# Neighbour rows added to m by the gather itself, in the h stage and the last stage of a graph kernel

**Trace summary.** How to read it: one execution, slowest core, us unless ns; L and a number is a source line. 1 busy time by engine, 2 the same in 40 slices (tenths; PEclk the granted TensorE clock), 3 DMA queues, 4 the chain that set the end, 5 groups by cost and what they waited for, 6 DMA issues and landing times. The chain is left out here.

```text
span 1217.0 us, 15604 instructions
## 1 busy us (share of the span) xinstructions
PE 1042.3 (86%) x4756; PEld 799.0 (66%) x4756; DVE 777.3 (64%) x1801; ACT 544.6 (45%) x914; POOL 795.3 (65%) x767
## 2 busy tenths in 40 slices
PE   4699898966289999996699979999799899999884
PEld 2487676745268888872477757777577666766663
DVE  7666666638466666642577855555477666688874
ACT  3455555722134444431344534343344445566652
POOL 6268878736777756455866656665665575588883
PEclk9799999988589999996799989999899999999998
DMA  8422222120233353215654322232343576656682
GB/s 266 155 77 66 77 77 77 44 49 17 68 55 104 96 156 122 88 58 164 200 163 153 130 73 92 78 96 73 113 136 123 165 239 232 218 172 215 211 281 89
DMA packets 91702, 154.28 MB, mean 127 GB/s; under 512 B 36562, under 2 KB 36812, under 8 KB 91370
## 3 DMA queue, kind: packets, MB, share of 16 engines
q0 software_dynamic: 37200, 79.00, 22.2%
q1 hardware_dynamic: 53056, 71.79, 17.8%
q10 hardware_dynamic: 1364, 2.50, 0.8%
HBM read 102.07 MB, written 67.95 MB: 140 GB/s over the span
## 5 line engine op out<-in xcount | busy, mean ns | idle before, releaser
L190 PE MATMUL n_mm<-w_slot_hi,n_hi 128*128 128x512 f32 (+2 forms) x276 | 114.9, 416 | 1.1 <-DVE n_lo L2191 1.1
L1586 POOL DMA_INDIRECT out<-n_s,node_of x39 | 39.9, 1024 | 108.6 <-ACT n_s L1655 68.5
L190 PE MATMUL n_mm<-w_slot_lo,n_hi 128*128 128x512 f32 (+2 forms) x276 | 109.2, 396 | 0.0
L190 PE MATMUL n_mm<-w_slot_hi,n_lo 128*128 128x512 f32 (+2 forms) x276 | 109.1, 395 | 0.0
L330 ACT ACTIVATE waste<-key_row,key_col 125x2500 bf16<-125x2500 f32 x40 | 94.7, 2369 | 5.7 <-PEq L160 5.7
L297 POOL DMA_INDIRECT order<-node_i,place_i x79 | 78.6, 994 | 24.1 <-issue 24.1
L190 PE MATMUL n_mm<-w_dense_hi,n_hi 128*128 128x512 f32 x196 | 90.2, 460 | 2.5 <-DVE n_h L1709 2.5
L190 PE MATMUL n_mm<-w_dense_lo,n_hi 128*128 128x512 f32 x196 | 78.6, 401 | 0.0
L190 PE MATMUL n_mm<-w_dense_hi,n_lo 128*128 128x512 f32 x196 | 78.3, 399 | 0.0
L1580 POOL TENSOR_TENSOR n_xs<-n_xs,half_c 128x512 f32<-128x512 f32 (+1 forms) x59 | 76.2, 1293 | 2.1 <-DMA n_xs<-in_x,node_of 0.8
L1574 POOL DMA_INDIRECT n_xs<-in_x,node_of x59 | 59.4, 1008 | 17.1 <-issue 16.8
(11 more groups left out here) (395 smaller groups left out, 3377.1 us busy)
## 6 DMA issues: line engine op xcount, KB each, us to landing
neigh<-res SPq DMA_DIRECT2D x60, 256.0 KB, 3.1
x_src<-x SPq DMA_DIRECT2D x20, 256.0 KB, 2.0
z_rows<-z SPq DMA_DIRECT2D x20, 256.0 KB, 2.6
z_rows<-res SPq DMA_DIRECT2D x20, 256.0 KB, 2.4
n_xs<-x_src SPq DMA_DIRECT2D x20, 256.0 KB, 3.1
x_mid<-n_x SPq DMA_DIRECT2D x19, 256.0 KB, 2.3
m_mid<-n_h SPq DMA_DIRECT2D x19, 256.0 KB
n_xs<-x_mid SPq DMA_DIRECT2D x19, 256.0 KB, 2.9
```

The lines of the kernel that those rows point to most:

```text
L190: last = nc.tensor.matmul(bank[0:m, :], a[:, k, 0:m], b[:, k, :], start=(n == 0), stop=(n == 3 * KC - 1))
L1586: self.pool.indirect_dma_start(out, bass.IndirectOffsetOnAxis(ap=node_of[0:m, c:c + 1], axis=0), s2[c % NS][0:m, :], None, bounds_check=se ...
```

**Timings so far.**

| | us |
|---|---|
| median of 3 runs | 1220.49 |
| lowest of them | 1218.18 |
| the profiled execution | 1218.71 |
| span of the profiled execution | 1217.0 |
| busy: TensorE (PE) | 1042.3 |
| busy: VectorE (DVE) | 777.3 |
| busy: ScalarE (ACT) | 544.6 |
| busy: GpSimd (POOL) | 795.3 |

**Computes.**

```python
def _graph_conv(x, W0, W1, b, diag, edge_vals, edge_src, edge_dst):
    self_term = diag[:, None] * (x @ W0)
    msgs = edge_vals[:, None] * (x @ W1)[edge_src]
    neigh = jax.ops.segment_sum(msgs, edge_dst, num_segments=n)
    return jax.nn.relu(self_term + neigh + b)
...
h = _graph_conv(x, W0_1, W1_1, b1, ...)
h = _graph_conv(h, W0_2, W1_2, b2, ...)
return (h + x) * 0.5
```

**Patch.** The bias is no longer added when the sums are stored. It is added once to m: for the source tiles in the attention stage, where the scaling of m moves from ScalarE to VectorE, and for the others in the step that makes m. In both stages the gather's buffer is filled with m (ScalarE copies it, or the DMA queue loads it straight into the buffer) and the indirect DMA is issued with `compute_op=ALU.add`, so that it adds the neighbour rows to what lies there. The addition on VectorE (h stage) and the one on GpSimd (last stage) are gone, with their buffers; TensorE transposes the gather's buffer.

```diff
-                def keep_m(a):
...
-                    nc.scalar.activation(m_all[0:T, bass.ds(a.t, 1), :].rearrange("p o d -> p (o d)"), m_ps[0:T, :], ACT.Copy,
-                                         scale=fields_src[0:T, a.t, TDIAG:TDIAG + 1].bitcast(F32))\
...
+                def keep_m(a):
...
+                    nc.vector.scalar_tensor_tensor(m_all[0:T, a.t, :], m_ps[0:T, :], fields_src[0:T, a.t, TDIAG:TDIAG + 1].bitcast(F32),
+                                                   neigh_b[0:T, 0:D], ALU.mult, ALU.add).then_inc(a_mcp, 1)
...
                             sp.dma_start(x1r[b][0:m, :], x1_mid[first:first + m, :]).then_inc(r_x1[b], 16)
-                            sp.dma_start(mr[b][0:m, :], m_mid[first:first + m, :]).then_inc(r_m[b], 16)
+                            sp.wait_ge(r_h2, r - NB + 1)
+                            sp.dma_start(nb[r % NB][0:m, 0:D], m_mid[first:first + m, :]).then_inc(r_m[r % NB], 16)
...
                         pool.indirect_dma_start(hnb[b4][:, :], None, neigh1, bass.IndirectOffsetOnAxis(ap=in_place[:, t:t + 1], axis=0),
-                                                bounds_check=bound["E"], oob_is_err=False).then_inc(h_nb[b4], 16)
+                                                bounds_check=bound["E"], oob_is_err=False, compute_op=ALU.add).then_inc(h_nb[b4], 16)
...
                     def fetch_nb(r):
                         b = r % NB
                         pool.wait_ge(r_fill, r + 1)
+                        if not of_src(r):
+                            pool.wait_ge(r_m[b], 16 * uses(r, NB, ET + (r - ET) % NB))
                         alone(pool)
 
                         pool.indirect_dma_start(nb[b][0:listed(r), :], None, neigh, bass.IndirectOffsetOnAxis(ap=slots_at(r), axis=0),
-                                                bounds_check=bound["E"], oob_is_err=False).then_inc(r_nb[b], 16)
-
-                    def add(r):
...
-                        nc.gpsimd.tensor_tensor(h1r[b][0:m, :], rows, nb[r % NB][0:m, 0:D], ALU.add).then_inc(r_h, 1)
+                                                bounds_check=bound["E"], oob_is_err=False, compute_op=ALU.add).then_inc(r_nb[b], 16)
...
                 def fill(t):
                     if t >= 4:
-                        act.wait_ge(h_pre, t - 3)
+                        act.wait_ge(h_t, t - 3)
...
-                    nc.scalar.activation(hnb[t % 4][0:T, :], neigh_b[0:T, 0:D], ACT.Copy).then_inc(h_fill, 1)
+                    nc.scalar.activation(hnb[t % 4][0:T, :], m_all[0:T, t, :], ACT.Copy).then_inc(h_fill, 1)
...
-                    nc.scalar.activation(nb[r % NB][:, :], neigh_b[:, :], ACT.Copy).then_inc(r_fill, 1)
+                    m, rows = height(r), nb[r % NB]
...
+                    if of_src(r):
+                        nc.scalar.activation(rows[0:m, 0:D], m_all[0:T, r, :], ACT.Copy)
+                    nc.scalar.activation(rows[0:listed(r), D:2 * D], neigh_b[0:listed(r), D:2 * D], ACT.Copy).then_inc(r_fill, 1)
...
-                        nc.vector.scalar_tensor_tensor(res[b][0:TC, :], sum_ps[t % NSUM][0:TC, :], 1.0 if s.first else 1.0 / 3.0,
-                                                       neigh_b[0:TC, s.c0:s.c0 + D], ALU.mult, ALU.add).then_inc(s.res, 1)
+                        nc.vector.tensor_scalar(res[b][0:TC, :], sum_ps[t % NSUM][0:TC, :], 1.0 if s.first else 1.0 / 3.0, None, ALU.mult)\
+                            .then_inc(s.res, 1)
...
-                        nc.vector.tensor_tensor(pre[b][0:T, :], m_all[0:T, t, :], hnb[b4][0:T, :], ALU.add).then_inc(h_pre, 1)
...
-                        pe.wait_ge(h_pre, t + 1)
+                        pe.wait_ge(h_nb[t % 4], 16 * (t // 4) + 16)
...
-                        pe.wait_ge(r_h, r + 1)
+                        pe.wait_ge(r_nb[r % NB], 16 * uses(r, NB))
```

More of the change, by code:

```diff
@@ L1313, in high_x @@
                     nc.scalar.activation(hi_x[b][:, :, 0:T], chunks(tp_x[:, :]), ACT.Copy).then_inc(a_hx, 1)
-                def keep_m(a):
[L1316 to L1319, removed]
-                    nc.scalar.activation(m_all[0:T, bass.ds(a.t, 1), :].rearrange("p o d -> p (o d)"), m_ps[0:T, :], ACT.Copy,
-                                         scale=fields_src[0:T, a.t, TDIAG:TDIAG + 1].bitcast(F32))\
-                        .then_inc(a_mcp, 1)
                 def keep_z(a):
@@ L1339, in step @@
                     at(norm, a)
-                    at(keep_m, a.later(-1))
                 tiles(act, step, ET, UN, before=4, after=2)
@@ L1425, in low_x @@
                         .then_inc(a_lx, 1)
+                def keep_m(a):
+                    dve.wait_ge(a_mmm, a.t + 1)
+                    dve.wait_ge(a_f[a.buf(5)], 16 * a.use(5) + 16)
+                    if a.t >= KEYS:
+                        dve.wait_ge(a_m, min((a.t - KEYS + 1) * D // T + 1, ET))
+                    nc.vector.scalar_tensor_tensor(m_all[0:T, a.t, :], m_ps[0:T, :], fields_src[0:T, a.t, TDIAG:TDIAG + 1].bitcast(F32),
+                                                   neigh_b[0:T, 0:D], ALU.mult, ALU.add).then_inc(a_mcp, 1)
                 def step(a):
@@ L1436, in step @@
                     at(scale, a)
+                    at(keep_m, a.later(-1))
                 tiles(dve, step, ET, UN, before=3, after=1)
@@ L1705, in hidden @@
                     dve.wait_ge(n_t2, c - 1)
[L1706 to L1710, removed]
+                nc.vector.scalar_tensor_tensor(h1[b][0:m, :], bank1(c)[0:m, :], column(c, TDIAG).bitcast(F32), neigh_b[0:m, 0:D],
+                                               ALU.mult, ALU.add).then_inc(n_h1, 1)
             def low2(c):
@@ L1808, in build @@
             NG, NSUM, NRES, UN = 6, 2, 4, 4
-            PACK, NB, NO, NROW = 8, 6, 6, 2
+            PACK, NB, NO = 8, 6, 6
             LAST = ET + MID - FREE
@@ L1816, in build @@
             res = [sb(f"res{b}", [P, D]) for b in range(NRES)]
-            pre, z = res[0:2], res[2:4]
+            z = res[2:4]
             hi = [sb(f"h_hi{b}", [P, KC, P], F32R) for b in range(2)]
@@ L1824, in build @@
             keys_rows = keys_ps[0:TC, 0:TC]
+            h_blank, r_blank = sem('h_blank'), sem('r_blank')
             s_blank, s_key, s_m = sem("s_blank"), sem("s_key"), sem("s_m")
             h_nb, h_store = sems("h_nb", 4), sems("h_store")
-            h1r = [sb(f"r_h{b}", [P, D]) for b in range(NROW)]
             rows_out = s2 + res[0:NO - NS]
@@ L1831, in build @@
             X0 = (MID - 8) % NX
[L1832 to L1836, removed]
+            x1r = [xs[(X0 + b) % NX] for b in range(8)]
+            r_x1, r_m, r_nb, r_out = sems("r_x1", 8), sems("r_m", NB), sems("r_nb", NB), sems("r_out", NO)
+            (r_fill, r_t, r_hi, r_lo, r_mm, r_h2, r_s, r_st, r_ag, r_dev, r_rec, r_off, r_res) = (
+                sem(f"r_{n}") for n in ("fill", "t", "hi", "lo", "mm", "h2", "s", "st", "ag", "dev", "rec", "off", "res"))
+            h_fill, h_t, h_hi, h_lo, h_mm, h_z = (sem(f"h_{n}") for n in ("fill", "t", "hi", "lo", "mm", "z"))
             class Sums:
@@ L2007, in rest @@
                     for k in range(-4, LAST + 4):
-                        last(add, k + 1)
                         last(fetch_nb, k + 3)
@@ L2018, in _ @@
                     nodes.step(k)
-                pool.wait_ge(h_pre, ET)
+                pool.wait_ge(h_t, ET)
                 for b in range(2):
@@ L2051, in fill @@
                     if t >= 4:
-                        act.wait_ge(h_pre, t - 3)
+                        act.wait_ge(h_t, t - 3)
                     else:
                         act.wait_ge(sum1.sum, ET - NG + t + 1)
-                    nc.scalar.activation(hnb[t % 4][0:T, :], neigh_b[0:T, 0:D], ACT.Copy).then_inc(h_fill, 1)
+                        nc.scalar.activation(hnb[t % 4][96:P, :], neigh_b[96:P, 0:D], ACT.Copy).then_inc(h_blank, 1)
+                        act.wait_ge(h_blank, t + 1)
+                    nc.scalar.activation(hnb[t % 4][0:T, :], m_all[0:T, t, :], ACT.Copy).then_inc(h_fill, 1)
                 def hidden():
@@ L2088, in fill_nb @@
                         act.wait_ge(sum2.sum, ET)
-                    nc.scalar.activation(nb[r % NB][:, :], neigh_b[:, :], ACT.Copy).then_inc(r_fill, 1)
+                    m, rows = height(r), nb[r % NB]
+                    if r < NB:
+                        nc.scalar.activation(rows[96:P, 0:D], neigh_b[96:P, 0:D], ACT.Copy).then_inc(r_blank, 1)
+                        act.wait_ge(r_blank, r + 1)
+                    if of_src(r):
+                        nc.scalar.activation(rows[0:m, 0:D], m_all[0:T, r, :], ACT.Copy)
+                    nc.scalar.activation(rows[0:listed(r), D:2 * D], neigh_b[0:listed(r), D:2 * D], ACT.Copy).then_inc(r_fill, 1)
                 def rest_first():
@@ L2145, in sums, with keep_sum @@
                 def sums(s):
-                    def add_bias(t):
+                    def keep_sum(t):
                         b = t % NRES
@@ L2158, in sums @@
                             prepare(t + 3)
```

(12 more changed lines are left out.)

**Forecast.** TensorE was to set the last stage's pace, with VectorE close behind. From 1220.5 us, minus 11 (last stage), minus 1.5 (h stage), plus 0.5 (attention stage), about 1208.5; predicted 1208 us, 8 times in 10 between 1199 and 1222.

**Effect.** Run time stayed within half a per cent, up by 0.33%.

The changed kernel takes 1223.21 us (median of 20 runs, 1221.58 to 1228.84); the kernel before, beside it, 1219.32. The ratio is 1.0033 (interval 1.0021 to 1.0045): slower by about 4 us, clear of the measurement's noise and the opposite of what was forecast.

A forecast was written before the change was run, and what follows sets the result against it.

The forecast's parts named there:

- what bounds the last stage: Last stage: without GpSimd's additions, some 52 us, TensorE sets the pace with VectorE close behind; at most 15.5 plus 1.3 us won.
- the allowance for VectorE and the transfers: Last stage: VectorE near its limit, adding gathers' extra reading and m's earlier load leave 11 of the 16.8 us.
- The strongest way to the other side: Last stage: slow adding gathers cost 1.5 us per tile after the first 20, 30 us lost against 7 won, about 1244 us.
- The sum: Whole kernel: 1220.5 - 11 - 1.5 + 0.5, about 1208.5 us, from the last, h and attention stages.
- the other stages: Attention and h stages: 0 to 3 us lost in the first, 1 to 2 us won in the second.
- The scaling of m on VectorE: Attention stage: 0.67 us for each of 20 tiles falls where VectorE waits for the next transposition; 0 to 3 us lost.
- The h stage: h stage: TensorE busy 91.1 of 100 us, VectorE 55.9; leaving out VectorE's addition gives 1 to 2 us.

**Why the prediction was wrong.**

**The main cause of the outcome.** A gather that adds holds the DMA engines longer than a plain one for the same bytes. In the last third of the last stage, where the gathers are fullest (in the kernel before, GpSimd's queue moves 1.54 MB from 1112 to 1134 us and 4.19 MB from 1156 to 1178), the engines are then full, and TensorE waits for gathers as long as it had waited for GpSimd's addition. With plain gathers in that stage, which leave m out of the gathered rows, and nothing else altered, the kernel took 1211.1 us instead of 1223.2, and GpSimd's queue needed 46 us of engine time for each MB instead of 70. Tile by tile, counted by VectorE's addition of the `x` rows, one for each of the 40 tiles, the first 30 take 99.3 us in every variant instead of 108.5 before; the last ten, 40.3 us before, take 49.7 to 50.1 in the three executions with adding gathers, whatever else was altered, and 37.2 to 37.4 in the two with plain gathers and nothing put behind them. That cancels the gain; what makes the kernel slower than before, by 4 us, is a second and smaller cost, the fills ahead of the stage (below): with these alone rearranged the kernel took 1220.4 us, 1.0002 times the time before. Two rivals fell: with m loaded early into other buffers the kernel still took 1221.6 us, and with plain gathers but GpSimd held 0.46 us longer for each it took 1213.2.

**Half right: what bounds the last stage.** It was said that TensorE sets the pace once GpSimd's additions are gone, with VectorE close behind. GpSimd's pace did go: in the chain that ended last before, its scatters followed each other after 3.83 or 3.84 us, and a tile now takes 3.40 to 3.43, up to the 30th. But that is VectorE's pace, kept from the first tile on, while TensorE does a tile in 3.25 us as long as it is ahead. TensorE's busy time of 84.55 of 85 us from 1060 to 1145 us does not show this: from 1068 to 1090 us it counts as busy for 22.00 of 22 us with 111 instructions in the changed kernel, and for just as long with 106 where it goes at VectorE's pace (fills spread). GpSimd was to keep about 70 us of work in the stage and kept 93.7: each of its 40 gathers now takes 0.53 us longer to issue, some 21 us in all. With plain gathers and GpSimd held about as long, the kernel took 1213.2 us instead of 1211.1: this is not what cost the gain.

**Wrong: the allowance for VectorE and the transfers.** Of 16.8 us (the waits for GpSimd and one addition) the prediction kept 11, so it charged 5.8 for all that stood against the gain. The charge was all of it: from VectorE's first addition of `x` rows to its last the stage takes 149.0 us, before 148.8. The adding gathers alone cost 12.5 us of this, all in the last ten tiles (49.7 us, with plain ones 37.2); with plain ones the stage takes 136.5. The prediction named what did it, the reading of what is added to, beside the share of 0.92 of the DMA engines, and took it as a deduction from a gain, where it is a new limit. From 1145 to 1178 us the two queues took 51.0% and 34.5% of the engines' time before; at 70 us for each MB instead of 51 the first alone needs 70%, and both together about 105%, so that not even the old pace can be kept. The strongest way to the other side, adding gathers that slow the tiles after the first 20, was thus the right one in its mechanism; it was priced at 30 us lost against 7 won, and came out at 9.2 us won over the first 30 tiles and 9.4 lost over the last ten.

**Missing: the seam ahead of the last stage.** The sum had no term for ScalarE. The first four buffers now take twelve instructions in place of four, one after the other, ahead of node steps that TensorE needs. TensorE idled 6.04 us and came back at the lower of its two clock levels (granted clock 0.59 from 1036 to 1044 us, before 1.00), and the stage started 5.9 us later in relation to the stages before it. With the fills placed between the node steps the kernel took 1220.4 us: 2.8 us of the cost reach the end by the medians, 3.8 by the ratios.

**Small, but not a gain: the other stages.** The sum had 1.0 us won in them. The scaling of m on VectorE (0.74 us a tile) was to cost 0 to 3 us in the attention stage; from 284 us to its last tile the changed kernel loses 0.5 us against the one trace of the kernel before, and its five variants lose 0.1 or nothing. The h stage was to win 1 to 2 us; from its first tile to its last it won 1.0 (in the variants 0.2 to 1.1). But a seam like the other stands ahead of it, which the sum did not have either: six fills take ScalarE from 693.4 to 697.3 us, where three took 1.7 us, and from the last store of the sums to the first h tile it is 32.9 us instead of 31.0 (in the variants 32.7 to 33.1). No run rearranged these. From 284 us to the last matmul of the second sums, the changed kernel and its five variants lose 0.6 to 1.2 us.

**What the sum was worth without the two costs.** It ended at 1208.5 us. With plain gathers and with the fills between the node steps the kernel took 1208.9 us. For the last stage the gain was sized well, 11 us forecast and 12.3 measured without the adding gathers (136.5 instead of 148.8); what pays for it was not. That the totals agree within half a microsecond is partly luck: the other stages lost about 1 us where 1 was to be won, and the kernel without the two costs leaves m out of the rows.

**What to carry to other kernels.**

Moving this addition from an engine into a transfer did not remove the work, it moved it to the DMA engines: before doing so elsewhere, read their share in the stretch where the gathers are fullest, not the mean of the stage (here 0.67 for the stage and 0.92 in its fullest part). And where a change adds small instructions to an engine with time to spare, look at what stands behind them in its order: twelve fills at a seam cost TensorE six idle microseconds and its clock. To find what will bound a stage, compare the spacing of the tiles on each engine and not the busy shares: VectorE's 3.38 us a tile stood in the first tiles of the kernel before, and it became the pace of the changed one.

**What the runs showed of the hardware.**

An adding gather is dearer in two places: its issue holds GpSimd for 1.56 us instead of 1.03, and the queue that carries it takes about 1.4 to 1.6 times the engine time for each MB (70 us from 1145 to 1178 us, against 51 in the kernel before and 46 with plain gathers in the changed one; from 1060 to 1100 us, where the engines are not full, 71 against 49 and 45), although the scatters in the same queue are plain in all of them. The Trainium skill, "DMA: Bandwidth & Descriptors", section "Rules for kernel authors", says that an accumulating DMA reads its destination and writes it later; the longer engine time agrees with that extra read, but no run here shows the read by itself. The same page's section "Issuing engines are not separate DMA queues" says that all issuing engines' transfers run on the same 16 DMA engines; the two queues' shares, 71.1% and 32.5% at the same time, agree: together they are all that there is.
